# Casts and loads of the first head earlier, FFN scales through DRAM, output weights behind an exchange, the last half tile in quarters

## What was changed

- The first head's last cast on ScalarE (weight chunks 4 and 5) stands ahead of the emptying of x tile 6, and the one on VectorE (chunks 6 and 7) ahead of the normalising of x tile 7. Loads of x tiles 10 to 12 are issued one unit earlier, and the second x tile of a unit is normalised at the head of the next unit.
- The FFN column scales are written to DRAM by a DMA in unit 13 (4 bytes for each of 1024 elements) and read back to all partitions by a DMA in unit 14 (512 KB). The 8 multiplications with diagonals, their copies and their waits go.
- Loads 0 to 2 of the output weights wait for the exchange of their unit; each is 1 MB. The second group of weights of head 2 is loaded in unit 6 and not in unit 7.
- FFN tiles 0 and 1 are rounded and transposed one unit earlier, tile 2 one unit earlier too, and the rounding of tile 3 and its transpose are moved ahead of FFN work on tile 2.
- The last half of the last row tile is made as two quarters of 256 columns, each with its own store; the last quarter's addition runs on VectorE.

```diff
...
     d_cs = nc.dram_tensor("cs_in", [128, 2 * S], BF16, kind="ExternalInput").ap()
     d_msk = nc.dram_tensor("msk_in", [128, H * 128], BF16, kind="ExternalInput").ap()
     d_cols = nc.dram_tensor("cols_in", [128, 2 * H * NT], F32, kind="ExternalInput").ap()
-    d_id = nc.dram_tensor("ident", [128, 128], F32, kind="ExternalInput").ap()
     d_idb = nc.dram_tensor("identb", [128, 128], BF16, kind="ExternalInput").ap()
+    d_rsc = nc.dram_tensor("rhs_scales", [NC, 128], F32, kind="Internal").ap()
     d_out = nc.dram_tensor("out", [S, D], F32, kind="ExternalOutput").ap()
     def sb(name, cols, dtype):
...
             s.dma_start(out=sw[0:64, p, :], in_=qk[64:128, p, :]).then_inc(s_swp[p], 16)
             s.dma_start(out=sw[64:128, p, :], in_=qk[0:64, p, :]).then_inc(s_swp[p], 16)
             if u == 0:
-                x_loads(s, range(8, 10))
+                x_loads(s, range(8, 12))
             if u == 1:
-                x_loads(s, range(10, 12))
-                s.dma_start(out=idf, in_=d_id).then_inc(s_idf, 16)
-            if u == 2:
                 s.wait_ge(s_cA, 2)
                 s.wait_ge(s_cD, 3)
-                x_loads(s, range(12, 14))
+                x_loads(s, range(12, 13))
+            if u == 2:
+                x_loads(s, range(13, 14))
                 s.dma_start(out=cs[:, 2048:4096], in_=d_cs[:, 2048:4096]).then_inc(s_cs[2], 16)
             if u == 3:
                 x_loads(s, range(14, 16))
...
                     d_x[128 * (n - NC):128 * (n - NC) + 128, :]
                 s.dma_start(out=xs[:, 1024 * (n % 2):1024 * (n % 2) + 1024], in_=src
                             ).then_inc(s_sin[n % 2], 16)
+            if u == R0 + NC:
+
+                s.wait_ge(s_side, NC)
+                s.dma_start(out=d_rsc.rearrange("n p -> p n"), in_=rsc,
+                            allow_slow_non_contiguous=True).then_inc(s_rsc[0], 16)
+            if u == R0 + NC + 1:
+                s.wait_ge(s_rsc[0], 16)
+                s.dma_start(out=rsb.rearrange("p (n r) -> p n r", n=NC),
+                            in_=d_rsc.unsqueeze(0).to_broadcast([128, NC, 128])).then_inc(s_rsc[1], 16)
             if u == 28:
                 s.wait_ge(s_fill, 6 * 28)
                 for i in range(3):
...
         for i in range(3, NXF):
             s.dma_start(out=xf[:, i, :], in_=d_x[128 * i:128 * i + 128, :]).then_inc(s_xf[i], 16)
         for i in range(NT):
-            for hf in range(2):
+            for hf in range(2 if i < NT - 1 else 1):
                 s.wait_ge(s_fot, 2 * i + hf + 1)
                 s.dma_start(out=d_out[128 * i:128 * i + 128, 512 * hf:512 * hf + 512],
                             in_=xf[:, i % NXF, 512 * hf:512 * hf + 512]).then_inc(s_out[i % 2], 16)
...
                 s.wait_ge(s_out[(i - 1) % 2], 32 * ((i - 1) // 2 + 1))
                 s.dma_start(out=xf[:, n % NXF, :], in_=d_x[128 * n:128 * n + 128, :]
                             ).then_inc(s_xf[n % NXF], 16)
+
+        i = NT - 1
+        s.wait_ge(s_fot, 2 * NT)
+        s.dma_start(out=d_out[128 * i:128 * i + 128, 512:768], in_=xf[:, i % NXF, 512:768]).then_inc(s_outl, 16)
+        s.wait_ge(s_last, 1)
+        s.dma_start(out=d_out[128 * i:128 * i + 128, 768:1024], in_=xf[:, i % NXF, 768:1024]).then_inc(s_outl, 16)
         s.wait_ge(s_out[0], 32 * (NT // 2))
-        s.wait_ge(s_out[1], 32 * (NT // 2))
+        s.wait_ge(s_out[1], 32 * (NT // 2) - 16)
+        s.wait_ge(s_outl, 32)
     def head_wqk(g, h):
...
             g.wait_ge(s_p, npl[0])
             g.tensor_tensor(fcl[:, c:c + 1], ycl[:, c:c + 1], hlf[:, 0:1], ALU.pow).then_inc(s_f, 1)
+        def out_weights(k):
+
+            g.dma_start(out=wo[:, 4 * k:4 * k + 4, :],
+                        in_=d_wo[512 * k:512 * k + 512, :].rearrange("(c p) f -> p c f", p=128)
+                        ).then_inc(s_wo[k], 16)
+
         g.wait_ge(s_init, 1)
         for i in range(4):
             rstd(i)
         for u in range(NU + 1):
-            if u >= 29:
-                k = u - 29
-
+            if u == NU:
                 g.wait_ge(s_fill, 6 * u)
-                g.dma_start(out=wo[:, 4 * k:4 * k + 4, :],
-                            in_=d_wo[512 * k:512 * k + 512, :].rearrange("(c p) f -> p c f", p=128)
-                            ).then_inc(s_wo[k], 16)
+                out_weights(3)
             if u == 0:
                 for i in range(4, 8):
...
             if u >= 1:
                 factor(4 * u - 4)
                 factor(4 * u - 3)
+            if NU - 3 <= u < NU:
+
+                g.wait_ge(s_fill, 6 * u)
+                g.wait_ge(s_swp[u % 2], 32 * (u // 2 + 1))
+                out_weights(u - (NU - 3))
+            if u >= 1:
+                factor(4 * u - 2)
             if u in X_N and len(X_N[u]) > 1:
                 rstd(X_N[u][1])
-            if u >= 1:
-                factor(4 * u - 2)
             if u == 6:
                 g.wait_ge(s_fill, 6 * 6)
                 head_wqk(g, 2)
                 head_wvg(g, 2, 0)
-            if u == 7:
                 head_wvg(g, 2, 1)
             if 8 <= u < 28 and u % 4 < 3:
...
         for i in range(NT):
             for hf in range(2):
                 g.wait_ge(s_gt, 2 * i + hf + 1)
-                xh = xf[:, i % NXF, 512 * hf:512 * hf + 512]
-                g.tensor_add(xh, gt[:, hf, :], xh).then_inc(s_fot, 1)
+                n = 512 if i < NT - 1 or hf == 0 else 256
+                xh = xf[:, i % NXF, 512 * hf:512 * hf + n]
+                g.tensor_add(xh, gt[:, hf, 0:n], xh).then_inc(s_fot, 1)
     def vector(v):
...
             v.tensor_scalar(dst, xt, MAGIC, MAGIC, ALU.add, ALU.subtract).then_inc(s_side, 1)
-        def diagonals(g):
-            if g:
-                v.wait_ge(s_bF, g)
-            else:
-                v.wait_ge(s_idf, 16)
-            v.wait_ge(s_v, nv[0])
-            for k in range(4):
-                ins = v.tensor_scalar(dia[:, 128 * k:128 * k + 128], idf,
-                                      rsc[:, 4 * g + k:4 * g + k + 1], None, ALU.mult)
-            ins.then_inc(s_dia, 1)
-
         def row_scales():
             def c3(a):
...
         normalise(5)
         stats(7)
         normalise(6)
-        normalise(7)
         v.wait_ge(s_wf[2], 16)
         v.tensor_copy(wvg[0][:, 6:8, :], wvg_f[:, 3072:4096].rearrange("p (c f) -> p c f", c=2)
                       ).then_inc(s_cD, 1)
+        normalise(7)
         rope_cos(0)
         rope_sin(0)
         stats(8)
...
             xn = X_N.get(u, ())
             mask(4 * a)
             keys(a)
+            if len(X_N.get(u - 1, ())) > 1:
+                normalise(X_N[u - 1][1])
             if a >= 1:
                 floor(4 * a - 1)
             side_first(u)
...
                 stats(xn[0])
             if a >= 1:
                 ztile(4 * a - 1)
-            if u == NU:
-                quantise(2)
             mask(4 * a + 1)
             side_scale(u)
             floor(4 * a)
             if u < NU:
                 rope_cos(u)
             if u == NU:
-                v.wait_ge(s_bD, 2)
+                v.wait_ge(s_rsc[1], 16)
                 ffn_drain(0)
             mask(4 * a + 2)
             ztile(4 * a)
...
                 normalise(xn[0])
             floor(4 * a + 1)
             side_second(u)
+            if u == NU:
+                quantise(3)
             mask(4 * a + 3)
             ztile(4 * a + 1)
             side_third(u)
-            if len(xn) > 1:
-                stats(xn[1])
             floor(4 * a + 2)
             if u < NU:
                 rope_sin(u)
+            if len(xn) > 1:
+                stats(xn[1])
             if u == NU:
                 ffn_drain(1)
             ztile(4 * a + 2)
-            if len(xn) > 1:
-                normalise(xn[1])
-            if u == R0 + NC:
-                diagonals(0)
-            if u == R0 + NC + 1:
-                diagonals(1)
-            if u == NU - 2:
-                quantise(0)
-            if u == NU - 1:
-                quantise(1)
-            if u == NU:
-                quantise(3)
+            if NU - 3 <= u < NU:
+                quantise(u - (NU - 3))
         floor(4 * NU - 1)
         ztile(4 * NU - 1)
         ffn_drain(2)
...
                 v.wait_ge(s_g2, n + 1)
                 if i:
                     v.wait_ge(s_fot, 2 * (i - 1) + hf + 1)
-                v.tensor_tensor(gt[:, hf, :], ps_o[n % 3][:, 0:512],
-                                g2[:, i % 4, 512 * hf:512 * hf + 512], ALU.mult).then_inc(s_gt, 1)
+                w = 512 if n < 2 * NT - 1 else 256
+                v.tensor_tensor(gt[:, hf, 0:w], ps_o[n % 3][:, 0:w],
+                                g2[:, i % 4, 512 * hf:512 * hf + w], ALU.mult).then_inc(s_gt, 1)
             if i + 3 < NT:
                 ffn_drain(i + 3)
             if i + 4 < NT:
                 quantise(i + 4)
+
+        i = NT - 1
+        v.wait_ge(s_wF, 2 * NT + 1)
+        v.tensor_tensor(gt[:, 1, 256:512], ps_o[2 * NT % 3][:, 0:256],
```

(67 more changed lines are left out.)

## The computation

```python
xn = layernorm(x)
q, k, v, g = xn @ wq, xn @ wk / sqrt(128), xn @ wv, xn @ wg      # 8 heads: 128 for q, k; 256 for v, g
qk = (rotate(q) @ rotate(k).T) * decay_mask                      # causal, by head
out = (qk / clip(abs(qk.sum(-1)), 1)) @ v
out = silu(g) * rms_normalise(out)                               # 2048 x 2048
s = out @ wo                                                     # 2048 x 1024
lq, ls = int8_round(xn, by row)                                  # rounded values and their scales
rq, rs = int8_round(rhs, by column)
ffn = (lq @ rq) * ls * rs                                        # 2048 x 1024
return x + s * silu(ffn)
```

## Where the time went without the edit

| | |
|---|---|
| time, median of 3 runs | 626.34 us (625.36 to 626.97) |
| the profiled execution's own time | 626.74 us |
| its span, slowest core (all cores 620.7 to 625.0) | 625.0 us |
| TensorE (PE) busy | 592.1 us, 95% |
| VectorE (DVE) busy | 362.1 us, 58% |
| ScalarE (ACT) busy | 296.4 us, 47% |
| GpSimd (POOL) busy | 198.9 us, 32% |
| chain that ended last: PE, DMA, DVE | 88%, 5%, 2% |

### Its profile

How to read it: one execution, slowest core, us unless ns; L and a number is a source line. 1 busy time by engine, 2 the same in 40 slices (tenths; PEclk the granted TensorE clock), 3 DMA queues, 4 the chain that set the end, 5 groups by cost and what they waited for, 6 DMA issues and landing times.

```text
span 625.0 us, 12581 instructions; the slowest of 8 cores (620.7 to 625.0 us)
## 1 busy us (share of the span) xinstructions
PE 592.1 (95%) x3453; PEld 310.3 (50%) x3520; DVE 362.1 (58%) x774; ACT 296.4 (47%) x806; POOL 198.9 (32%) x349
## 2 busy tenths in 40 slices
PE   1889999999999999999999999999999999999996
PEld 0444555555555555555555555555544444444443
DVE  6766675666666766666766676556644343433421
ACT  2465666566665655655565556555632222222200
POOL 2333343333333333333342333323221222222123
PEclk9999999999999999999999999999999999999999
DMA  8994421364433442452533443376712232322212
GB/s 233 318 194 110 134 72 52 72 140 114 100 85 71 99 114 74 89 115 65 123 86 85 97 123 85 121 114 103 179 45 84 85 119 83 97 91 93 76 51 84
DMA packets 24433, 66.83 MB, mean 107 GB/s; under 512 B 3120, under 2 KB 3376, under 8 KB 23984
## 3 DMA queue, kind: packets, MB, share of 16 engines
q1 hardware_dynamic: 19088, 50.80, 26.9%
q0 software_dynamic: 5136, 15.21, 14.9%
q10 hardware_dynamic: 144, 0.03, 0.0%
HBM read 64.45 MB, written 8.39 MB: 117 GB/s over the span
## 4 chain that ended last, share of the span: by engine, by line
PE 88%; DMA 5%; DVE 2%; issue 2%; ACT 1%; POOL 1%; SPq 1%; POOLq 0%; DVEq 0%; ACTq 0%
PE psP L944 31%; PE psO L1139 18%; PE psP L941 16%; PE psP L1050 9%; PE psT L904 6%; DMA zt_r<-x_tm 3%; PE psO L1004 2%; PE psO L1000 2%; PE psS L1025 2%; DMA sw_r<-qk_r 1%; PE psC L975 1%; PE psP L959 1%; PE psO L959 1%; ACT xn_r L753 0%; DVE bst L472 0%
## 5 line engine op out<-in xcount | busy, mean ns | idle before, releaser
L944 PE MATMUL psP<-wt_r,xn_r 128*128 128x512 bf16 x959 | 229.6, 379 | 1.9
L944 PEld LDWEIGHTS psP<-wt_r,xn_r 128*128 128x128 bf16 x992 | 91.8, 98 | 89.6 <-issue 0.5
L941 PE MATMUL psP<-xn_r,wt_r 128*128 128x512 bf16 x497 | 121.9, 385 | 2.2 <-ACT xn_r L753 1.2
L397 POOL TENSOR_TENSOR ep<-ep 128x1 f32<-128x1 f32 x128 | 42.5, 332 | 228.7 <-DVE ep L512 228.6
L1139 PE MATMUL psO<-xn_r,zt_r 128*128 128x512 bf16 x497 | 112.0, 379 | 0.8
L786 ACT CAST vt<-psP 128x256 bf16<-128x256 f32 x126 | 46.9, 372 | 88.9 <-PE psP L944 85.8
L399 POOL TENSOR_TENSOR ep<-ep,sm 128x1 f32<-128x1 f32 x128 | 82.7, 646 | 19.3 <-POOL ep L397 1.4
L521 DVE SCALAR_TENSOR_TENSOR zs<-psO,ep,gs 128x256 bf16<-128x256 f32 x128 | 61.6, 482 | 36.5 <-POOL ep L399 35.4
L493 DVE TENSOR_TENSOR scb<-psC,msk 128x128 bf16<-128x128 f32 x128 | 36.7, 287 | 77.1 <-PE psC L975 76.8
L452 POOL TENSOR_TENSOR wt_r<-sw_r,wt_r 128x512 f32<-128x512 f32 x32 | 40.4, 1263 | 124.6 <-DVE sw_r L740 124.6
L1139 PEld LDWEIGHTS psO<-xn_r,zt_r 128*128 128x128 bf16 x512 | 49.5, 98 | 57.3
(11 more groups left out here) (77 smaller groups left out, 667.0 us busy)
## 6 DMA issues: line engine op xcount, KB each, us to landing
zt_r<-x_tm SPq DMA_DIRECT2D x16, 512.0 KB, 7.0
sw_r<-qk_r SPq DMA_DIRECT2D x64, 128.0 KB, 2.3
xs<-x_tm SPq DMA_DIRECT2D x16, 512.0 KB, 3.6
wt_r<-x_tm SPq DMA_DIRECT2D x16, 512.0 KB, 3.8
out<-wt_r SPq DMA_DIRECT2D x32, 256.0 KB, 2.0
wt_r<-wvg POOLq DMA_DIRECT2D x14, 512.0 KB, 5.4
xs<-rhsT SPq DMA_DIRECT2D x8, 512.0 KB, 3.7
xn_r<-wo POOLq DMA_DIRECT2D x4, 1024.0 KB, 11.8
```

What stands on the lines that cost most here:

```text
L397: step(g.tensor_tensor(ycl[:, c:c + 1], wcl[:, c:c + 1], ssq[:, c:c + 1], ALU.add))
L941: ins = t.matmul(b[:, 0:512], wqk[h % 2][:, c, 128 * k:128 * k + 128], xnT[:, tg, c, :], start=(c == 0), stop=(c == NC - 1))
L944: ins = t.matmul(b[:, 0:512], xnT[:, tg, c, 128 * (k - 2):128 * (k - 2) + 128], wvg[h % 2][:, c, :], start=(c == 0), stop=(c == NC - 1))
```

## On the chip

Change in run time: +0.86%.

The changed kernel takes 631.26 us (median of 6 runs, 629.06 to 633.88) against 626.01 us before: a ratio of 1.0086, interval 1.0053 to 1.0119. It is 5 us slower where 7 us less were forecast.

What follows compares the result with a forecast made beforehand. TensorE was taken to bound the kernel, busy 592.1 of 625.0 us; 1.5 + 1.8 + 0.7 + 2.1 + 1.1 = 7.2 us off 626.3 gave 619.1 us. Predicted: 619.3 us, 617.4 to 622.8 in 8 of 10 cases.

Steps and rivals of the forecast that it cites:

- the two DMAs that replace TensorE's multiplications: Column scales written to DRAM and read back: claimed to have hundreds of microseconds until the scales are read; no cost counted.
- The strongest way to the other side: Write of 1024 single elements occupies the exchanges' queue; TensorE waits some 10 us, ending at 629 us; slower: chance 0.04.
- The cast: First unit's values waited 2.3 us for ScalarE's cast; 2.0 us taken off, half a microsecond given back, 1.5 us net.
- The start of the FFN: Waits of 1.1 us for emptying a transpose and 1.1 us for rounding tile 3; both come sooner, 1.8 us off.
- The diagonals: Multiplication of diagonals holds TensorE 1.1 us in each of two units and goes: 2.1 us off.
- The exchange slowed by a load of output weights: A score wait behind an exchange that took 8 us beside that load; with the load behind it, 0.7 us goes.
- The tail: Behind the last matmul, 0.69 us of VectorE and 1.26 of GpSimd become two steps of about 0.4: 1.1 us less.

## Afterwards

### Why the prediction was wrong

It forecast 619.3 us, from 7.2 us of waits and matmuls taken off; the kernel took 631.3.

**The main cause.** The prediction said of the two DMAs that replace TensorE's multiplications that they "have hundreds of microseconds until the scales are read", and gave them no price. That looks only at when their result is needed. The write of 1024 single 4-byte elements side by side into 4 KB of DRAM makes transfers beside and behind it crawl for some 17 us, whatever their queue: a weight load of another queue took 22.0 us in place of 5.2. The kernel needs some of these transfers within that time: exchanges, and x tiles that VectorE reduces ahead of the masks. TensorE of the slowest core stood 9.9 us behind such a tile. With the same elements 512 bytes apart (and the scales left out of the FFN) the kernel takes 621.8 us, with 32 bytes in a piece (and the columns given one another's scales) 621.4 us, both against 626.3 us for the kernel before; with the scales' write and read back alone put into the kernel before it takes 633.5 us. The place of the elements thus decides nearly 10 us, and the sign of the change.

**The strongest way to the other side** was told as this write, with late exchanges, waits of 10 us in all and 629 us, at a chance of 0.04 for slower. Late exchanges are part of what happened, and the size was near; the chance was much too low: the rows before held no DMA of single elements, so nothing spoke for a harmless one. Its mechanism, that the write occupies the queue that also carries the exchanges, was wrong, so the near size is in part luck: issued from ScalarE's queue the write costs the same (631.8 us), and its own packets take 9 ns each.

**The other terms** are read from the kernel with pieces of 32 bytes, which has all parts of the change and no stall. It ends 4.9 us below the kernel before where 7.2 us were summed up. The table is worked out from timelines of TensorE, one execution of each kernel: differences of starts, means of the eight cores, in us. A row "unit 6 to 7" goes from one unit's key transpose to the next one's.

| stretch | before | pieces of 32 bytes | changed kernel |
|---|---|---|---|
| first query fill to the first fill of unit 1 | 17.5 | 15.2 | 14.9 |
| key transpose of unit 0 to that of unit 4, in all | 55.9 | 57.5 | 57.2 |
| unit 6 to 7 | 13.2 | 14.1 | 14.1 |
| unit 12 to 13 | 13.1 | 13.1 | 14.0 |
| unit 13 to 14 | 13.5 | 12.6 | 20.5 |
| unit 14 to 15 | 13.5 | 12.6 | 13.6 |
| unit 28 to 29 | 12.6 | 12.5 | 12.5 |
| unit 30 to 31 | 12.8 | 11.9 | 11.9 |
| first FFN matmul to the first of the output projection | 15.5 | 14.0 | 14.1 |
| from there to the end of the span | 166.1 | 165.1 | 164.9 |

- The write: from unit 12 to 14 the changed kernel has 34.5 us where the one with pieces of 32 bytes has 25.6, 8.9 us on the mean core; the time is that of the slowest.
- The cast: the wait of 2.3 us for ScalarE's cast went and 2.3 us came off, a little more than the 2.0 priced. But the four units behind it are 1.6 us longer, where half a microsecond was allowed for: 0.7 us is left of the forecast 1.5. TensorE's waits there are for VectorE's masks, keys and rotated queries, so the likely reason is that TensorE comes earlier and VectorE's list doesn't; the new order of that list and the earlier x loads were not run apart from it.
- The start of the FFN, where TensorE waited for a transpose to be emptied and for tile 3 to be rounded: 0.9 us and 1.5 us came off around it, 2.4 in place of 1.8, though ScalarE's gates now cost TensorE a wait of 0.7 us.
- The diagonals: 1.9 us (0.95 in each of two units), forecast 2.1.
- The exchange slowed by a load of output weights: 0.1 us, forecast 0.7. The wait was read from core 0; the other seven cores had none in that unit. Three of them waited 0.3 to 0.5 us for a later exchange, at the start of the FFN; that belongs to the line on the FFN's start.
- The tail: 1.0 us, forecast 1.1.
- Not in the sum at all: from unit 6 to 7, 0.9 us more, a wait of TensorE for a late exchange (1.2 us on core 4). The change loads the second group of head 2's weights in unit 6, right behind the first. On core 4 from 118 to 140 us weight loads take 13.0 us to land where they took 6.9 before, and exchanges 5.4 where they took 2.5. The earlier x tiles are not in it: the last was issued at 72 us. No run puts the weight load back by itself.

These come, without the write, to 5.2 us (0.7 + 2.4 + 1.9 + 0.1 + 1.0 - 0.9), near the 4.9 measured. With the scales back on TensorE and all else kept the kernel took 0.9959 of the time before, with pieces of 32 bytes 0.9931, so the scales' part would be worth about 2 us if its write were harmless.

### What to carry to other kernels

A small DMA off the critical path is not free because its result is needed late: ask what its traffic does to the transfers that are needed soon. A column of single elements, written side by side into DRAM, held this kernel's reads for 17 us; the same data in pieces of 32 bytes, or 512 bytes apart, cost nothing that shows, so choose the layout in DRAM so that each partition writes one run, and try the write alone first. Cutting the write into eight DMAs, whose elements still stood side by side, made it worse (658.8 us). (A kernel that does so and also gives each column its own scale was not run.) And read a wait on all cores before it is priced: one of those summed up here, 0.7 us, stood on a single core.

### What the runs showed of the hardware

The packets of the elements pass at once, and the transfers behind them pay. The DMA rows of the changed kernel, core 2, from 207 to 209 us and from 209 to 223 us:

```profile
DMA packets 1062, 0.03 MB, mean 16 GB/s; under 512 B 1055, under 2 KB 1055, under 8 KB 1062
...
q1 hardware_dynamic: 1062, 0.03, 33.1%
...
DMA packets 23, 0.09 MB, mean 7 GB/s; under 512 B 0, under 2 KB 0, under 8 KB 23
...
q0 software_dynamic: 23, 0.09, 78.3%
```

1062 packets, nearly all of them elements, are done in 2 us, 0.331 x 16 x 2 us / 1062 = 10 ns each. In the 14 us behind them the 16 engines moved 23 packets of weights, 0.783 x 16 x 14 us / 23 = 7.6 us each against 0.36 us in the kernel with the elements 512 bytes apart. The Trainium skill, "DMA: Bandwidth & Descriptors", section "Rules for kernel authors", says that a strided last dimension becomes one descriptor per element; the packets here agree. The same page, section "Specifications", says that the DMA does read-modify-write below 512 bytes; if that alone set the price, the elements 512 bytes apart would have cost as much as those side by side, and they cost nothing that shows (621.8 against 631.3 us). That the memory takes neighbouring elements one after another is the reading which fits all runs: with the write cut into eight DMAs, 128 elements in one 512-byte row stalled about as long as eight rows of 128 do in the single write (on core 2, in stretches of 3 us, at most 19 packets moved in each for 15 us behind the elements of the first piece, and at most 8 for 15 us behind those of the whole write). It is argued, not shown; how near is too near was tried only at 4 bytes, at 32-byte pieces and at 512 bytes, and always with eight cores at once.

Engines stood in this time without a releaser on their own core that the profile can name ("remote"). The timeline of VectorE and ScalarE, changed kernel, core 2:

```profile
214.65 0.29 DVE L512 TENSOR_TENSOR scb<-psC,msk 128x128 bf16<-128x128 f32 x1 [5.17 <-remote]
...
219.99 0.59 ACT L785 CAST qk_r<-psP 128x512 bf16<-128x512 f32 x1 [4.75 <-remote]
```

Between 200 and 236 us six of the eight cores of the changed kernel have such stops of over 2 us, the longest 6.6 us; the kernel before has none there, and those with 32-byte pieces or with the elements apart have none above 0.3 us. So the stops come with the dense write.

The Trainium skill, "Runtime: NRT & Kernel Launch", section "Instruction fetch mechanics", says that engines fetch their instructions in blocks by DMA. Between 209 and 223 us core 2 moved no packet of the instruction queues, as the rows above show; that these two engines stood for instructions fits, and no run here shows it.
